# V quantised head by head inside attention, K's parts turned in full blocks, the first head's keys kept on chip

### What is the reference?

```python
x = x + tanh(g_xattn) * xattn(layernorm(x), ctx)   # x (4,512,512), ctx (4,1024,512)
x = x + tanh(g_ffn) * ffn(layernorm(x))            # ternary 512 -> 2048 -> 512, LN, SiLU, GELU

def xattn(x, cond):                     # 16 heads of 32, 2048 queries, 4096 keys
    q = fq_sym((x @ Wq + bq) * scale, axis=-1)     # per row and head
    k, v = split(cond @ Wkv + bkv)
    k = fq_sym(k, axis=-1)                         # per row and head
    v = fq_sym(v, axis=keys)                       # one scale per column, max over all 4096 keys
    attn = fq_unsigned(softmax(q @ k.T), axis=-1)  # max / 255
    return (attn @ v) @ Wp + bp

def fq_sym(x, axis):
    s = maximum(max(abs(x), axis) / 127, 1e-8)
    return clip(round(x / s), -127, 127) * s
```

### Which lines change?

V's biased f32 tiles are stored to DRAM in groups of 8 while the tile loop runs, and only the column maxima stay on chip. In attention GpSimd takes the maxima over the partitions, VectorE derives scale and reciprocal in unit 1, and for each head V is loaded in f32, scaled by GpSimd (once per 16 units), and rounded in two ScalarE operations. K's three parts lie in three contiguous spans of 512 columns, so a tile is turned in 12 blocks of 128 x 128 instead of 16 of 128 x 96; head h's parts are then rows of three blocks. The first head's keys go by three more stores per two tiles straight into its buffer, which now lives through both stages, and its queries are loaded during the key stage. The unpacking casts are two of 2048 elements instead of four of 1024.

```diff
+def part(parts, a):
+
+    return parts[:, a * CT:(a + 1) * CT, :].rearrange("p k c -> p (k c)")
...
-        parts = [c.sb(f"parts{i}", [P, H, 3, D], BF16) for i in range(2)]
+        parts = [c.sb(f"parts{i}", [P, 3 * CT, P], BF16) for i in range(2)]
...
-        v_raw = c.sb("v_raw", [P, KT, C], F32)
-        v_max = c.sb("v_max", [P, C], F32)
+        v_max = kept["v_max"]
         v_low = c.sb("v_low", [P, C], F32)
-        v_top = c.sb("v_top", [P, C], F32)
-        v_inv = c.sb("v_inv", [P, C], F32)
         GRP = 8
-        v_int = [c.sb(f"v_int{i}", [P, H, GRP, D], BF16) for i in range(2)]
-        k_stage = [c.sb(f"k_stage{i}", [3 * D, H, 2 * P], BF16) for i in range(2)]
+        v_stage = [c.sb(f"v_stage{i}", [P, H, GRP, D], F32) for i in range(2)]
+        k_stage = [c.sb(f"k_stage{i}", [P, 3 * CT, 2 * P], BF16) for i in range(2)]
...
+        K_STORES, V_STORES = 4, 4
...
+                    i, j = (g - 3) // GRP - 1, (g - 3) % GRP
+                    if 0 <= i < KT // GRP - 1 and j < V_STORES:
+                        store_values(i, j)
+                    if g == KT + 3:
+                        for j in range(V_STORES):
+                            store_values(KT // GRP - 1, j)
+
                     if s % 2 and live(g - 4, KT):
+                        cols, slot = ds((g - 5) * P, 2 * P), (s - 4) % 4 // 2
                         after(sp, parts_kept, 2 * (g - 3))
-                        sp.dma_start(t["k_parts"][:, :, ds((g - 5) * P, 2 * P)].rearrange("h p r -> p h r"),
-                                     k_stage[(s - 4) % 4 // 2][:, :, :]).then_inc(k_stored[(s - 4) % 4 // 2], 16)
-
-                pipelined(sp, KT, UNROLL, 5, step)
-
-                for i in range(KT // GRP):
-                    sp.wait_ge(v_int_ready, (i + 1) * GRP)
-                    sp.dma_start(t["v_ints"][:, :, i * GRP * D:(i + 1) * GRP * D].rearrange("h p k -> p h k"),
-                                 v_int[i % 2][:, :, :, :].rearrange("p h k d -> p h (k d)")).then_inc(v_stored[i % 2], 16)
+                        for a in range(3):
+                            sp.dma_start(k_first[a * D:(a + 1) * D, cols],
+                                         k_stage[slot][0:D, a * CT, :]).then_inc(k_stored[slot], 16)
+                        sp.dma_start(t["k_parts"][:, :, cols].rearrange("n p r -> p n r"),
+                                     k_stage[slot][:, :, :]).then_inc(k_stored[slot], 16)
+
+                def store_values(i, j):
+
+                    part = slice(j * H // V_STORES, (j + 1) * H // V_STORES)
+                    sp.wait_ge(v_biased, (i + 1) * GRP)
+                    sp.dma_start(t["v_raws"][part, :, i * GRP * D:(i + 1) * GRP * D].rearrange("h p k -> p h k"),
+                                 v_stage[i % 2][:, part, :, :].rearrange("p h k d -> p h (k d)")).then_inc(v_stored[i % 2], 16)
+
+                for a in range(3):
+                    sp.dma_start(q_first[a * D:(a + 1) * D, :], t["q_ints"][0, :, :]).then_inc(q_loaded, 16)
...
-                        after(pe, kv_math, NPER * (g - 2) + 1 if live(g - 2, KT) else 0)
+                        after(pe, v_biased, g - 1)
...
-                            for h in range(half * H // 2, (half + 1) * H // 2):
-                                last = pe.transpose(ps_t[half][0:3 * D, h % (H // 2), :],
-                                                    parts[r][:, h, :, :].rearrange("p a d -> p (a d)"), kept["identb"][:, :])
+                            for n in range(BLOCKS):
+                                last = pe.transpose(ps_t[half][:, n, :], parts[r][:, half * BLOCKS + n, :], kept["identb"][:, :])
...
-                            act.copy(k_stage[r // 2][:, half * H // 2:(half + 1) * H // 2, (r % 2) * P:(r % 2 + 1) * P],
-                                     ps_t[half][0:3 * D, :, :]).then_inc(parts_kept, 1)
+                            act.copy(k_stage[r // 2][:, half * BLOCKS:(half + 1) * BLOCKS, (r % 2) * P:(r % 2 + 1) * P],
+                                     ps_t[half][:, :, :]).then_inc(parts_kept, 1)
...
-                        pool.wait_ge(v_mag, 1)
-                        pool.partition_all_reduce(v_top[:, :], v_max[:, :], P, RMAX).then_inc(v_max_all, 1)
...
-                pool.wait_ge(v_math, 3)
-                for i in range(KT // GRP // 2, KT // GRP):
-                    block_ = v_raw[:, i * GRP:(i + 1) * GRP, :]
-                    pool.tensor_tensor(block_, block_, v_inv[:, :].unsqueeze(1).to_broadcast([P, GRP, C]), ALU.mult).then_inc(v_norm, 1)
...
-                        v_tile = v_raw[:, ds(g - 1, 1), :].rearrange("p a c -> p (a c)")
+                        i, j = (g - 1) // GRP, (g - 1) % GRP
+                        v_tile = v_stage[i % 2][:, :, j, :]
                         after(dve, v_ready, g)
                         after(dve, kv_math, done)
-                        dve.tensor_tensor(v_tile, ps_v[:, :], bkv[:, C:2 * C], ALU.add).then_inc(kv_math, 1)
+                        if j == 0:
+                            after(dve, v_stored[i % 2], 16 * V_STORES * (i // 2))
+                        dve.tensor_tensor(v_tile, heads(ps_v[:, :]), heads(bkv[:, C:2 * C]), ALU.add).then_inc(v_biased, 1)
...
-                dve.wait_ge(v_max_all, 1)
-                dve.tensor_scalar(kept["sv"][:, :], v_top[:, :], 1.0 / 127.0, 1e-8, ALU.mult, ALU.max).then_inc(v_math, 1)
-                dve.wait_ge(v_math, 2)
-                dve.reciprocal(v_inv[:, :], kept["sv"][:, :]).then_inc(v_math, 1)
-                dve.wait_ge(v_math, 3)
-                half = KT // GRP // 2
-                for i in range(2 * half):
-                    block_ = v_raw[:, i * GRP:(i + 1) * GRP, :]
-                    if i < half:
-                        dve.tensor_tensor(block_, block_, v_inv[:, :].unsqueeze(1).to_broadcast([P, GRP, C]), ALU.mult).then_inc(v_math, 1)
-                        dve.wait_ge(v_math, 4 + i)
-                    else:
-                        dve.wait_ge(v_norm, i - half + 1)
-                        dve.wait_ge(v_stored[i % 2], 16 * (i // 2))
-                    for j in range(GRP):
-                        dve.tensor_scalar(v_int[i % 2][:, :, j, :], heads(v_raw[:, i * GRP + j, :]), ROUND, -ROUND,
-                                          ALU.add, ALU.add).then_inc(v_int_ready, 1)
...
-        PIECES = 4
+        PIECES = 2
         HALF = KT // 2
-        k_head = [c.sb(f"k_head{i}", [3 * D, KEYS], BF16) for i in range(2)]
-        q_head = [c.sb(f"q_head{i}", [3 * D, ROWS], BF16) for i in range(2)]
+        k_head = [k_first, c.sb("k_head", [3 * D, KEYS], BF16)]
+        q_head = [q_first, c.sb("q_head", [3 * D, ROWS], BF16)]
...
-        K_PIECES, FIRST_PIECE = 8, 5
-        Q_WITH, V_WITH = (0, 2, 4), (5, 7)
-        KQ_LOADS, V_LOADS = 16 * (K_PIECES + len(Q_WITH)), 16 * len(V_WITH)
+        LOAD_UNITS, PER_PART, FIRST_PIECE = 8, 4, 5
+        Q_WITH, V_WITH = (0, 2, 4), (1, 3)
+        V_UNIT, V_FIRST = 12, 2
+        KQ_LOADS, V_LOADS = 16 * (3 * PER_PART + len(Q_WITH)), 16 * len(V_WITH)
...
-                    slot, cols = h % 2, slice(i * KEYS // K_PIECES, (i + 1) * KEYS // K_PIECES)
-                    sp.dma_start(k_head[slot][:, cols], t["k_parts"][h, :, cols]).then_inc(kq_loaded[slot], 16)
+                    slot = h % 2
+                    k, first = h // (P // D), h % (P // D) * D
+                    for n in range(3 * PER_PART * i // LOAD_UNITS, 3 * PER_PART * (i + 1) // LOAD_UNITS):
+                        a, cols = n // PER_PART, slice(n % PER_PART * KEYS // PER_PART, (n % PER_PART + 1) * KEYS // PER_PART)
+                        sp.dma_start(k_head[slot][a * D:(a + 1) * D, cols],
+                                     t["k_parts"][a * CT + k, first:first + D, cols]).then_inc(kq_loaded[slot], 16)
                     if i in Q_WITH:
                         part = Q_WITH.index(i)
                         sp.dma_start(q_head[slot][part * D:(part + 1) * D, :], t["q_ints"][h, :, :]).then_inc(kq_loaded[slot], 16)
                     if i in V_WITH:
-                        half = V_WITH.index(i) * KT * D // 2
-                        sp.dma_start(v_head[slot][:, half:half + KT * D // 2],
-                                     t["v_ints"][h, :, half:half + KT * D // 2]).then_inc(v_loaded[slot], 16)
-
-                for i in range(K_PIECES):
-                    load_piece(0, i)
+                        load_values(h, V_WITH.index(i))
+
+                def load_values(h, half):
+
+                    cols = slice(half * KT * D // 2, (half + 1) * KT * D // 2)
+                    if half == 0:
+                        after(sp, v_ready, h)
+                    sp.dma_start(v_raw[:, cols], t["v_raws"][h, :, cols]).then_inc(v_loaded, 16)
...
-                        pe.wait_ge(kq_loaded[slot], ((g >> 5) + 1) * KQ_LOADS)
+                        after(pe, kq_loaded[slot], ((g >> 5) + slot) * KQ_LOADS)
...
+                    if g == V_FIRST - 1:
+
+                        dve.wait_ge(v_max_all, 1)
```

(158 more changed lines are left out.)

8 lines of the change are left out of this document (4 added, 4 removed).

### What does the profiler show before the change?

One profiled execution on the slowest core, in us unless ns is written; L12 is line 12 of the kernel. 1 busy time (PEld: TensorE's weight loads), 2 busy tenths in 40 slices (PEclk: granted clock), 3 DMA queues, 4 the chain that ended last, 5 costly groups with the idle time before them and its releaser, 6 DMA issues. The chain is left out here.

```text
span 2034.2 us, 36978 instructions
## 1 busy us (share of the span) xinstructions
PE 1651.8 (81%) x14336; PEld 849.3 (42%) x14336; DVE 1832.6 (90%) x2532; ACT 1373.7 (68%) x1294; POOL 1390.2 (68%) x1693
## 2 busy tenths in 40 slices
PE   7899999328888888888888888888888877835546
PEld 3455555204444444444444444444444433312223
DVE  6798888969999999999999999999999947748887
ACT  4344444227888888888888888888888842497771
POOL 0122222509999999999999999999999984044431
PEclk9899999658999999999999999999999988877778
DMA  6533333147777777777767767667777661000001
GB/s 207 186 88 101 102 109 106 49 132 126 123 137 137 124 135 140 123 134 142 122 132 143 127 131 138 126 129 143 132 126 143 112 175 47 11 1 0 21 22 42
DMA packets 611760, 224.99 MB, mean 111 GB/s; under 512 B 539136, under 2 KB 588800, under 8 KB 611200
## 3 DMA queue, kind: packets, MB, share of 16 engines
q1 hardware_dynamic: 611008, 221.05, 53.0%
q0 software_dynamic: 576, 1.57, 0.2%
HBM read 65.27 MB, written 23.07 MB: 43 GB/s over the span
## 5 line engine op out<-in xcount | busy, mean ns | idle before, releaser
L752 DVE TENSOR_SCALAR_CACHE_REDUCE att_scaled<-att_scores,layer_nsq 128x1536 f32<-128x1536 f32 (+1 forms) x768 | 1199.2, 1633 | 19.2 <-PE att_scores L724 18.9
L798 ACT ACTIVATE att_pairs<-att_scaled,att_bias_row 128x4096 uint8<-128x4096 f32 x256 | 950.3, 3712 | 226.4 <-POOL att_bias_row L765 208.1
L774 POOL CAST att_probsT<-att_pairsT 128x1024 bf16<-128x1024 uint8 x1024 | 1020.7, 1039 | 20.8 <-DMA att_pairsT<-att_pairs 6.0
L724 PE MATMUL att_scores<-att_k_head,att_q_head 96*128 96x512 bf16 x2048 | 581.9, 387 | 183.7 <-DVE att_scaled L752 129.7
L711 PE MATMUL att_ps_o<-att_k_head,att_q_head 96*128 96x512 bf16 x1536 | 416.8, 381 | 3.6 <-ACT layer_o_sum L790 3.6
L724 PEld LDWEIGHTS att_scores<-att_k_head,att_q_head 96*128 96x128 bf16 x2048 | 159.2, 98 | 465.4 <-DVE att_scaled L752 303.3
L735 PEld LDWEIGHTS att_ps_o<-att_v_head,att_probsT 128*128 128x128 bf16 x8192 | 243.0, 96 | 63.1 <-POOL att_probsT L774 2.9
L735 PE MATMUL att_ps_o<-att_v_head,att_probsT 128*128 128x32 bf16 x8192 | 245.0, 176 | 1.7 <-POOL att_probsT L774 1.7
L711 PEld LDWEIGHTS att_ps_o<-att_k_head,att_q_head 96*128 96x128 bf16 x1536 | 150.4, 98 | 185.6 <-ACT layer_o_sum L790 3.8
L548 POOL TENSOR_TENSOR kv_rest<-kv_kq,kv_parts 128x512 f32<-128x512 f32 x32 | 38.4, 1199 | 193.5 <-ACT kv_parts L530 186.8
L762 POOL TENSOR_SCALAR att_low_row<-att_low 128x1 f32<-128x1 f32 x256 | 92.1, 360 | 48.7 <-DVE att_scaled L752 48.7
(11 more groups left out here) (143 smaller groups left out, 1687.4 us busy)
## 6 DMA issues: line engine op xcount, KB each, us to landing
k_parts<-kv_k_stage SPq DMA_DIRECT2D x16, 768.0 KB, 5.1
att_k_head<-k_parts SPq DMA_DIRECT2D x128, 96.0 KB, 3.0
q_w_in<-in_L_ffn_w_dram SPq DMA_DIRECT2D x32, 256.0 KB, 3.3
kv_weights_ctx_in<-in_ctx_dram SPq DMA_DIRECT2D x32, 256.0 KB, 4.4
kv_weights_w_in<-in_L_ffn_w_dram SPq DMA_DIRECT2D x32, 256.0 KB, 3.0
att_q_head<-q_ints SPq DMA_DIRECT2D x48, 128.0 KB, 2.6
q_x_in<-in_x_dram SPq DMA_DIRECT2D x16, 256.0 KB, 2.8
v_ints<-kv_v_int SPq DMA_DIRECT2D x4, 1024.0 KB, 5.2
```

The source lines that it names most:

```text
L724: last = pe.matmul(buffer[:, x:x + 512], q_head[slot][:, at:at + P], k_head[slot][:, STARTS[j] + x:STARTS[j] + x + 512], start=True, stop= ...
L752: dve.tensor_scalar(scaled[u][:, STARTS[j]:STARTS[j] + WIDTHS[j]], scores[(g * NCH + j) % 2][:, 0:WIDTHS[j]], kept["nsq"][:, g:g + 1], Non ...
L774: pool.tensor_copy(probsT[g % C_BUFS][:, parity * HALF + first:parity * HALF + first + HALF // 2, :] .rearrange("p k q -> p (k q)"), turne ...
L798: act.activation(pairs[g % R_BUFS][:, :].bitcast(U8).rearrange("p (c two) -> p two c", two=2), scaled[u][:, :].rearrange("p (two c) -> p t ...
```

### How long did it take before?

| stretch, us | TensorE busy | VectorE busy | ScalarE busy | GpSimd busy | granted clock |
|---|---|---|---|---|---|
| 97 to 371, key tiles | 270.1 | 241.4 | 121.2 | 72.1 | 1.00 |
| 371 to 412 | 4.0 | 38.1 | 7.4 | 23.5 | 0.55 |
| 412 to 430 | 0.0 | 8.8 | 0.9 | 0.0 | 0.50 |
| 430 to 1610, attention | 1038.0 | 1167.2 | 960.0 | 1112.6 | 0.98 |

### What did the forecast say?

The prediction took the hand-over as serial, TensorE as nearly always busy in the key tiles and VectorE as pacing attention, with GpSimd almost without slack. Sum: 2033 - 43 + 6 + 3 - 2 = 1997 us, range 1986 to 2012.

### Did it help?

The edit saved 1.6% of the run time.

The kernel takes 1998.63 us in the median of 4 runs (1997.66 to 2002.8), the kernel before on the same chip 2033.39 us. The ratio is 0.9838, with a 95% interval from 0.982 to 0.9856. The profiled execution took 1999.28 us, with a span of 1997.4 us.

What follows compares the result with a forecast made beforehand.

Steps and rivals of the forecast that it cites:

- The main term: Between last key tile and first scores: V's scaling and rounding leave the serial chain, saving 47 us, 43 us net.
- the hand-over: From last key tile to first score operation: 16 to 17 us remain, saving about 47 us.
- the tile loop: Key tiles: stores delaying context loads outweigh shorter turns and copies; about 6 us lost over 16 pairs of tiles.
- the slow clock: TensorE at the start of attention: a shorter pause may return 2 us of slow clock.
- Scale and reciprocal coming back on VectorE: Unit 1 of attention: scale and reciprocal return on VectorE, costing 0.4 + 3.4 us.
- the delay that was forecast: SyncE's queue in the key tiles: three further stores per two tiles put the context load about 1.1 us later.
- 0.27 was forecast for the turns: Key tiles on TensorE: four turns fewer per tile would save about 0.27 us.
- shorter ScalarE copies: Key tiles: shorter copies on ScalarE give back 0.4 us of the context load's 1.1 us delay.
- GpSimd in attention: Attention: scaling V costs 2.2 us per 16 units, two casts return perhaps 1.6; 3 us lost after buffers.
- The way to a slower kernel: Attention and key tiles: casts save nothing (35 us), late context loads cost 14 us, giving 2039 us; chance of slower 0.04.

### Why was the prediction right?

The forecast was 1997 us, in a range of 1986 to 2012; the time is 1998.63 us. The main term was right in mechanism and in size. That the sum came within 2 us is partly luck, as smaller misses cancel: the hand-over saved 1.3 us more than forecast, the tile loop cost 3.9 us more, attention lost 2.3 us less (apart from the scale), the slow clock gave back 2 us less, and the stretches before the first tile and after attention, whose work is unchanged, were 2.9 us shorter.

**The main cause.** V's scaling and rounding left the serial stretch between the last key tile and the first scores. That stretch fell from 63.5 to 15.2 us. Making this change alone (with the longer casts that make room for it) brought a kernel of 2029.28 us to 1993.76 us on the same chip, the whole of the measured gain; the layout of K and the straight-in keys together, as placed, added nothing. Of the 48.3 us that the stretch lost, V gives 40.5 (23.0 us are left with V moved alone) and the straight-in keys most of the rest, which the longer tile loop took back. Part of what V cost there was a collision: 17 us of the stretch were two roundings on VectorE, held up beside GpSimd's multiplications of V (last section).

**The hand-over.** The prediction put the first score operation 16 to 17 us after the last key tile and the saving at 47 us. Measured: 15.2 us and 48.3 us. It read the chain rightly: behind the last key tile the trace shows the parts (to 387.9 us), the turns, the copies (to 390.4) and the last stores, whose issue ends at 393.6, and scores begin on TensorE at 397.9.

**Scale and reciprocal coming back on VectorE.** Forecast 3.8 us; the scores stand still for 3.7 us in unit 1.

**The tile loop.** Forecast 6 us longer; measured 9.9 us. The mechanism was right: three more stores in front of a context load that was just in time. TensorE's waits for the context rose from 3.3 to 19.2 us. With the three stores left out the loop takes 268.3 us instead of 285.9, so they cost 17.6 us, 1.1 us for each two tiles, which is the delay that was forecast, although their issue took 1.79 us and not 1.1. The new layout of K returned 8.2 us (268.3 against 276.5 us with the old layout, both without these stores), 0.26 us a tile, where 0.27 was forecast for the turns. The step that missed is the sum: 1.1 us for each of 16 pairs less 0.27 us for each of 32 tiles is 9 us; taking off another 0.4 us a pair for shorter ScalarE copies gives 2.6; how 6 came about the forecast does not say. The copies are shorter (0.81 instead of 1.02 us), but no run measured what that alone returns. With the same stores issued behind the loads that they had held up, the loop took 268.2 us and the kernel 1977.35 us, so the bytes were not to blame.

**GpSimd in attention.** This step missed in sign. The prediction took 0.1 us a unit from the longer casts, less than the 2.2 us a head that V costs, and booked 3 us of loss. Measured, two casts take 3.73 us instead of 3.99 for four, and the unit 4.40 instead of 4.67: 16 x 0.27 = 4.3 us a head, more than the 2.37 us of scaling. GpSimd ends with more room than it had (16 x 4.40 + 2.4 = 72.8 us a head, against VectorE's 74.9), and attention grew by 4.4 us, of which 3.7 are the scale and its reciprocal, so 0.7 us stand against the 3 booked. The way to a slower kernel that the prediction named, casts that save nothing, at a price of 35 us, is real: with four casts the kernel took 2038.7 us, on a chip where the kernel before took 2029.28, and VectorE waited 54.6 us before its scores instead of 19.4.

**The slow clock.** Forecast 2 us back from a shorter pause of TensorE; nothing came back. The prediction took VectorE's 19 us of idle time as lying in attention, but 15.6 of the 19.2 us were the wait for the first scores, so only 3.6 us of waiting inside attention were there to be returned; after the change 4.2 us are left. TensorE's stretch at half clock after the first score is no shorter than before (last section).

### What carries over to other kernels?

Work that waits for a reduction over a whole stage need not stand between two stages: store the raw values, carry the maxima over, and do it piece by piece where the engines of the next stage have room. Before such a move, add up each engine's time per unit and make the room first; here a quarter of a microsecond per unit on GpSimd decided between 35 us gained and 9 us lost. A store issued ahead of a load that is just in time delays the load: here three such stores, 1.8 us of issue, cost 1.1 us in each of 16 rounds, and nothing behind the load.

### What did the runs show of the hardware?

**A shorter pause did not bring TensorE's clock back sooner.** Before, TensorE paused 46.2 us ahead of its first score matmul (391.4 to 437.6 us); after, 8.5 us. Busy time and granted clock by stretch, of the kernel before and then of the changed one (busy times of TensorE, its weight loads, VectorE, ScalarE and GpSimd; granted clock; DMA share; GB/s):

```profile
439.10:453.00 13.90, 9.87 (x22) 1.82 (x20) 13.15 (x17) 6.99 (x3) 1.13 (x4) 0.50 0.20 38
453.00:467.00 14.00, 11.12 (x25) 2.88 (x26) 12.51 (x16) 9.86 (x7) 11.25 (x16) 0.50 0.53 100
467.00:481.00 14.00, 13.00 (x138) 6.62 (x136) 12.83 (x17) 9.96 (x9) 11.68 (x16) 0.88 0.53 106
```

```profile
399.40:413.00 13.60, 8.81 (x19) 1.69 (x17) 13.19 (x15) 0.00 (x0) 1.80 (x1) 0.50 0.08 31
413.00:431.00 18.00, 12.68 (x37) 3.28 (x37) 16.03 (x22) 16.34 (x9) 12.64 (x16) 0.50 0.47 87
431.00:445.00 14.00, 13.00 (x150) 6.82 (x147) 13.61 (x17) 11.91 (x10) 12.09 (x10) 0.92 0.70 129
```

Both start attention at 0.50, which is 1.2 GHz. By the share of half clock in the stretches of 0.88 and 0.92, they leave it about 31 and 34 us after VectorE's first score operation. Until near the end of that time TensorE had the scores alone. The clock rose after the products with V, five units behind, had joined them (37 matmuls in the stretch before, 150 in the next), together with six matmuls that the kernel puts around each product only to keep TensorE busy. In the changed kernel they begin here, L728 being the extra matmuls, L741 the scores and L752 the product:

```profile
428.15 1.49 PE L728 MATMUL att_ps_o<-first_k_head,first_q_head 96*128 96x512 bf16 x3
429.43 1.49 PE L741 MATMUL att_scores<-first_k_head,first_q_head 96*128 96x512 bf16 x3
430.71 1.06 PE L752 MATMUL att_ps_o<-att_v_head,att_probsT 128*128 128x32 bf16 x32
```

**GpSimd held a VectorE operation for the whole of its own.** In the serial stretch of the kernel before, eight roundings of V took 2.77 us in all when VectorE was alone, but ran so beside GpSimd's multiplications of 8.99 us each (shortest, median and longest in ns; all eight, then the two that ran from 391 to 399 us):

```profile
L629 DVE TENSOR_SCALAR kv_v_int<-kv_v_raw x8: 412/836/9028, 386.5 to 407.9; 128x512 bf16<-128x512 f32 x8
L629 DVE TENSOR_SCALAR kv_v_int<-kv_v_raw x2: 9023/9026/9028, 389.6 to 398.6; 128x512 bf16<-128x512 f32 x2
```

Two of the eight were held, for 9.03 us from 389.63 and 9.02 us from 398.58, one beside each of GpSimd's two multiplications, which had started first; against 0.41 us each that is 17 us of VectorE's time. The Trainium skill, "SBUF — State Buffer", section "SBUF: two separate sides", says of the port pair that both engines share that it is "an exclusive lock", kept for a whole instruction. By that rule, the loser waits out the other's instruction, and the trace agrees: 9.03 us against 8.99. In attention the same engines ran side by side without it: no score operation lasts over 1.83 us in either kernel, although GpSimd scales V for 2.36 us beside them. The score operations read PSUM and the roundings SBUF; no run here changes that alone.

**The first reduction over partitions came late on GpSimd.** At the start of attention:

```profile
404.53 1.80 POOL L806 PARTITION_ALL_REDUCE att_v_top<-layer_v_max  x1 [16.59 <-issue]
413.15 0.38 POOL L785 TENSOR_SCALAR att_low_row<-att_low 128x1 f32<-128x1 f32 x1 [6.81 <-issue]
```

TensorE's first instruction of attention starts at 397.9 us, so about 6.6 us pass before the reduction, and 6.8 behind it, in which the profile shows nothing that GpSimd waited for. The kernel before has 5.9 and 6.8 us around its own reduction. At the start of each gap the trace has two MODIFY_POOL_CONFIG instructions on GpSimd, which the views leave out (398.15 and 398.19 us, 406.29 and 406.32 us). The Trainium skill, "GPSIMD Engine Reference", section "2.1 Instruction dispatch", says that the first call of a freshly loaded GpSimd kernel pays for loading its code, about 6 us. The trace agrees in size with its 6.6 and 6.8 us; that code was being loaded in these gaps no run here shows directly. The three score buffers hid it: VectorE had no wait for them at this point.
